# Attention scores from two rounded fp32 parts, two heads above one another in TensorE's array

**Profiler page.** How to read it: one execution, slowest core, us unless ns; L and a number is a source line. 1 busy time by engine, 2 the same in 40 slices (tenths; PEclk the granted TensorE clock), 3 DMA queues, 4 the chain that set the end, 5 groups by cost and what they waited for, 6 DMA issues and landing times.

```text
span 687.5 us, 11115 instructions
## 1 busy us (share of the span) xinstructions
PE 650.8 (95%) x4145; PEld 340.8 (50%) x4145; DVE 483.5 (70%) x884; ACT 384.4 (56%) x513; POOL 119.4 (17%) x196
## 2 busy tenths in 40 slices
PE   1989999999999989999999999999999899999997
PEld 1877443334334324433433333444342588888886
DVE  5777889999899858898998898984431384434343
ACT  3575445464666556665766666577779743333331
POOL 4544142402003101102110102023020200000000
PEclk9999999899999989999999999999999999999999
DMA  6767149100005900000870000400000000000000
GB/s 217 253 194 221 47 55 116 16 1 2 2 2 64 118 4 2 2 2 1 97 89 2 1 1 3 138 1 2 1 2 1 1 0 1 31 1 31 0 31 31
DMA packets 24407, 30.64 MB, mean 45 GB/s; under 512 B 2924, under 2 KB 21776, under 8 KB 24360
## 3 DMA queue, kind: packets, MB, share of 16 engines
q1 hardware_dynamic: 24360, 30.01, 21.2%
HBM read 21.32 MB, written 8.39 MB: 43 GB/s over the span
## 4 chain that ended last, share of the span: by engine, by line
PE 81%; ACT 6%; DVE 5%; DMA 4%; SPq 2%; issue 1%; POOL 0%; DVEq 0%; ACTq 0%
PE psA L1188 17%; PE psS L1155 16%; PE psT L1059 15%; PE psT L1170 15%; ACT PR L772 4%; DMA QA<-mrows 3%; PE psA L1223 3%; PE psS L1223 3%; DVE pmax L883 3%; PE psS L1059 3%; PE psS L1153 2%; PE psT L1110 1%; PE psT L1112 1%; PE psS L1252 1%; PE psA L1059 1%
## 5 line engine op out<-in xcount | busy, mean ns | idle before, releaser
L883 DVE TENSOR_REDUCE pmax<-psS 128x1 f32<-128x512 f32 (+3 forms) x560 | 340.1, 668 | 44.0 <-PE psS L1155 41.7
L772 ACT ACTIVATE PR<-psT 128x1024 f32<-128x1024 f32 (+3 forms) x320 | 271.0, 896 | 151.2 <-PE psT L1170 150.3
L1155 PE MATMUL psS<-KA,QA 96*128 96x512 bf16 (+2 forms) x832 | 184.4, 311 | 2.5 <-DVE pmax L883 1.5
L1170 PE MATMUL psT<-QA,KA 99*128 99x512 bf16 (+3 forms) x640 | 164.5, 352 | 8.1 <-DMA QA<-mrows 4.3
L1188 PE MATMUL psA<-PR,VG 128*32 128x512 f32 (+3 forms) x1280 | 149.8, 542 | 0.1
L1155 PEld LDWEIGHTS psS<-KA,QA 96*128 96x128 bf16 x832 | 65.6, 98 | 128.5 <-DVE pmax L883 84.1
L1170 PEld LDWEIGHTS psT<-QA,KA 99*128 99x128 bf16 x640 | 56.2, 99 | 81.9 <-ACT PR L772 30.4
L642 POOL TENSOR_SCALAR_AFFINE_SELECT PR<-PR 128x512 f32<-128x512 f32 x64 | 41.0, 640 | 200.3 <-ACT PR L772 198.3
L986 DVE SCALAR_TENSOR_TENSOR hf<-psT,cols,sg 128x512 f32<-128x512 f32 x32 | 24.0, 749 | 50.6 <-ACT sg L741 50.6
L741 ACT ACTIVATE sg<-psT,cols 128x512 f32<-128x512 f32 x32 | 22.0, 687 | 53.8 <-PE psT L1059 53.8
L1059 PE MATMUL psT<-X2h,UGh 128*128 (+1 forms) x128 | 50.5, 395 | 1.2 <-DVE UGl L977 1.2
(11 more groups left out here) (136 smaller groups left out, 675.4 us busy)
## 6 DMA issues: line engine op xcount, KB each, us to landing
scr<-parts SPq DMA_DIRECT2D x16, 384.0 KB, 3.1
QA<-scr SPq DMA_DIRECT2D x18, 256.0 KB, 13.6
KA<-scr SPq DMA_DIRECT2D x18, 256.0 KB, 15.7
xin<-L_attn_X SPq DMA_DIRECT2D x4, 512.0 KB, 5.8
X<-L_attn_X SPq DMA_DIRECT2D x1, 2048.0 KB, 7.9
out<-yst SPq DMA_DIRECT2D x4, 512.0 KB, 2.8
QA<-scr SPq DMA_DIRECT2D x24, 64.0 KB, 2.9
KA<-scr SPq DMA_DIRECT2D x24, 64.0 KB, 2.9
```

The source lines that it names most:

```text
L772: nc.scalar.activation(PR[:, u % PRING, h:h + EH, off:BW], psT[:, slot:slot + EH, off:BW], ACT.Exp, scale=float(DH) ** -0.5).then_inc(t_re ...
L883: nc.vector.tensor_reduce(pmax[:, (i // TPB) % 2, i % TPB, heads[0]:heads[-1] + 1, slot], psS[:, S_BANK[S_NO[s]], 0:len(heads) * width] .r ...
L1155: last = nc.tensor.matmul(bank[:, m * width:(m + 1) * width], QA[0:ROWS, g % 2, h, i * P:(i + 1) * P], KA[0:ROWS, g % 2, h, k0:k0 + width] ...
L1170: last = nc.tensor.matmul(psT[:, T_NO[s] % TRING * EH + m, off:BW], KA[0:ROWS + MROWS, g % 2, h + m, j * P:(j + 1) * P], QA[0:ROWS + MROWS ...
```

**Timings so far.**

| | before |
|---|---|
| median of three (us) | 689.8 |
| lowest, highest (us) | 688.7, 692.36 |
| span of the profiled execution (us) | 687.5 |
| TensorE busy (us) | 650.8 |
| VectorE busy (us) | 483.5 |
| ScalarE busy (us) | 384.4 |
| GpSimd busy (us) | 119.4 |

**Reference program.**

```python
Q, K, V = split_heads(Xn @ Wq + bq), split_heads(Xn @ Wk + bk), split_heads(Xn @ Wv + bv)
scores = jnp.einsum('bhqd,bhkd->bhqk', Q, K) / jnp.sqrt(jnp.float32(D_HEAD))
scores = jnp.where(causal, scores, -jnp.inf)
AV = jnp.einsum('bhqk,bhkd->bhqd', jax.nn.softmax(scores, axis=-1), V)
x = x + merge(AV) @ Wo + bo
x = fwht(layernorm(x) * SU_ug) / SCALE
x = jax.nn.silu(x @ W_gate.T * s_gate) * (x @ W_up.T * s_up)
out = x_res + (fwht(x * SU_dp) / SCALE) @ W_down.T * s_down
```

**Modification.** Q and K are split into two fp32r parts (rounded fp32) instead of three bf16 ones, with three slots of 16 rows and two rows for the maximum: 50 rows for one head. Even heads lie in partitions 0 to 49, odd ones in 64 to 113, and the matmuls of a pair are issued one after the other to different banks. Parts, operands and the rows of the maximum are 4 bytes wide; ScalarE's second and GpSimd's third part fall away. A maximum job fills two banks (one per half), its diagonal is in the same job, with the mask added in four half-height bf16 matmuls, and one reduction reads both banks (288 reductions instead of 560). The second scores go to three single banks, with one exponential for each head. The scheduler's estimates follow.

```diff
-Q_SLOTS = (0, 0, 0, 1, 1, 2)
-K_SLOTS = (0, 1, 2, 0, 1, 0)
+HALF = P // 2
+PAIRS = HG // 2
+Q_SLOTS = (0, 0, 1)
+K_SLOTS = (0, 1, 0)
-MROWS = 3
+MROWS = 2
-SRING = 3
-TRING = 4 // EH
+SRING = 2
+TRING = 3
...
 def max_jobs(i):
     full, rem = divmod(i, TPB)
-    jobs = [("diag", (0, 1, 2, 3), i * P, P, 0)]
-    per = BW // (rem * P) if rem else 0
-    for h in range(0, HG, per) if rem else ():
-        jobs.append(("part", tuple(range(h, h + per)), full * BW, rem * P, 1))
+    width = (rem + 1) * P
+    per = min(PAIRS, BW // width)
+    jobs = [(tuple(range(p, p + per)), full * BW, width, 0, True) for p in range(0, PAIRS, per)]
     for f in range(full):
-        for h in range(HG):
-            jobs.append(("part", (h,), f * BW, BW, 2 + f))
+        for p in range(PAIRS):
+            jobs.append(((p,), f * BW, BW, 1 + f, False))
...
-        QA, _ = put("QA", [P, 2, HG, SEQ], bf16, a_ops)
-        KA, _ = put("KA", [P, 2, HG, SEQ], bf16, a_ops + 2 * HG * SEQ * 2)
+        QA, _ = put("QA", [P, 2, PAIRS, SEQ], f32r, a_ops)
+        KA, _ = put("KA", [P, 2, PAIRS, SEQ], f32r, a_ops + 2 * PAIRS * SEQ * 4)
...
-        psS = ctx.enter_context(nc.psum_tensor("psS", [P, SRING, BW], f32))
-        psT = ctx.enter_context(nc.psum_tensor("psT", [P, 4, BW], f32))
+        psS = ctx.enter_context(nc.psum_tensor("psS", [P, 2 * SRING, BW], f32))
+        psT = ctx.enter_context(nc.psum_tensor("psT", [P, TRING, BW], f32))
...
-                    nc.scalar.activation(PR[:, u % PRING, h:h + EH, off:BW], psT[:, slot:slot + EH, off:BW],
-                                         ACT.Exp, scale=float(DH) ** -0.5).then_inc(t_read, 1)
+                    for m in range(2):
+                        n = T_NO[s + (m,)]
+                        act.wait_ge(t_filled, n + 1)
...
+                        nc.scalar.activation(PR[:, u % PRING, 2 * p + m, off:BW], psT[:, n % TRING, off:BW],
+                                             ACT.Exp, scale=float(DH) ** -0.5).then_inc(t_read, 1)
...
-                nc.vector.tensor_reduce(pmax[:, (i // TPB) % 2, i % TPB, heads[0]:heads[-1] + 1, slot],
-                                        psS[:, S_BANK[S_NO[s]], 0:len(heads) * width]
-                                        .rearrange("p (h n) -> p h n", n=width),
+                nc.vector.tensor_reduce(pmax[:, (i // TPB) % 2, i % TPB, 2 * pairs[0]:2 * pairs[-1] + 2, slot]
+                                        .rearrange("p (r m) -> p m r", m=2),
+                                        psS[:, bank:bank + 2, 0:len(pairs) * width]
+                                        .rearrange("p m (r n) -> p m r n", n=width),
                                         axis=AX.X, op=ALU.max).then_inc(s_read, 1)
...
-                if kind == "diag":
-                    nc.tensor.matmul(bank, identb[:, :], mask[:, :, :], start=True, stop=False)
-                for m, h in enumerate(heads):
-                    last = nc.tensor.matmul(bank[:, m * width:(m + 1) * width],
-                                            QA[0:ROWS, g % 2, h, i * P:(i + 1) * P],
-                                            KA[0:ROWS, g % 2, h, k0:k0 + width],
-                                            start=(kind != "diag"),
-                                            stop=(kind != "diag" or m == len(heads) - 1))
+                for n, p in enumerate(pairs):
+                    for m in range(2):
+                        at = slice(m * HALF, m * HALF + ROWS)
+                        last = nc.tensor.matmul(bank[m][:, n * width:(n + 1) * width],
+                                                QA[at, g % 2, p, i * P:(i + 1) * P],
+                                                KA[at, g % 2, p, k0:k0 + width],
+                                                start=(n == 0), stop=(not diag and n == len(pairs) - 1))
+                if diag:
+
+                    for swap in range(2):
+                        for m in range(2):
+                            at = slice(m * HALF, (m + 1) * HALF)
+                            last = nc.tensor.matmul(
+                                bank[m].rearrange("p (r n) -> p r n", n=width)[:, :, width - P:width],
+                                (identb, identsw)[swap][at, :], (mask, masksw)[swap][at, 0:len(pairs), :],
+                                start=False, stop=bool(swap))
                 last.then_inc(s_filled, 1)
 
             def exp_scores(s):
...
-                for m in range(EH):
-                    last = nc.tensor.matmul(
-                        psT[:, T_NO[s] % TRING * EH + m, off:BW],
-                        KA[0:ROWS + MROWS, g % 2, h + m, j * P:(j + 1) * P],
-                        QA[0:ROWS + MROWS, g % 2, h + m, b * BW + off:(b + 1) * BW],
-                        start=True, stop=True)
-                last.then_inc(t_filled, 1)
+                for m in range(2):
+                    at = slice(m * HALF, m * HALF + ROWS + MROWS)
+                    nc.tensor.matmul(psT[:, T_NO[s + (m,)] % TRING, off:BW],
+                                     KA[at, g % 2, p, j * P:(j + 1) * P],
+                                     QA[at, g % 2, p, b * BW + off:(b + 1) * BW],
+                                     start=True, stop=True).then_inc(t_filled, 1)
```

More of the change, by code:

```diff
@@ L111, in plan @@
     units = [(g, b, j) for g in range(GROUPS) for b in range(BLOCKS) for j in range(TPB * (b + 1))]
-    expq = [u + (h,) for u in units for h in range(0, HG, EH)]
+    expq = [u + (p,) for u in units for p in range(PAIRS)]
     avq = list(units)
@@ L150, in plan @@
             steps.append(st)
[L151 to L154, removed]
+            pairs, _, width, _, diag = max_jobs(st[2])[st[3]]
+            cols = len(pairs) * width
+            t += (cols + diag * len(pairs) * 2 * P) / 2400
+            dve = max(dve, t + TO_READER) + 2 * cols / 960 + 0.1
             s_read.append(dve + TO_PE)
@@ L161, in plan @@
         elif kind == "exp":
-            g, b, j, h = expq.pop(0)
+            g, b, j, p = expq.pop(0)
             w = BW - max(j - TPB * b, 0) * P
[L164 to L168, removed]
+            t += w / 2400
+            steps.append(("exp", g, b, j, p))
+            for _ in range(2):
+                act = max(act, t + TO_READER) + w / 1200 + 0.13
+                t_read.append(act + TO_PE)
+            if p == PAIRS - 1:
                 exp_at[g, b, j] = act + TO_PE + (1.5 if is_diag(b, j) else 0.0)
@@ L239, with s_last @@
 S_STEPS = [s for s in ORDER if s[0] in ("max", "rowmaxT", "norm", "oT", "oproj", "x2T")]
-T_STEPS = [s for s in ORDER if s[0] in ("exp", "prep")]
+T_STEPS = [x for s in ORDER if s[0] in ("exp", "prep")
+           for x in ([s + (0,), s + (1,)] if s[0] == "exp" else [s])]
 S_NO = {s: n for n, s in enumerate(S_STEPS)}
 T_NO = {s: n for n, s in enumerate(T_STEPS)}
-S_BANK = [n % SRING if s not in TAIL else n % 2 for n, s in enumerate(S_STEPS)]
-S_PREV = [max([m for m in range(n) if S_BANK[m] == S_BANK[n]], default=None) for n in range(len(S_STEPS))]
+S_BANKS = [(2 * (n % SRING), 2 * (n % SRING) + 1) if s not in TAIL else (n % 2,) for n, s in enumerate(S_STEPS)]
+S_BANK = [x[0] for x in S_BANKS]
+S_PREV = [max([m for m in range(n) if set(S_BANKS[m]) & set(S_BANKS[n])], default=None) for n in range(len(S_STEPS))]
+def s_last(bank):
+    return max(n for n, x in enumerate(S_BANKS) if bank in x)
 def t_done(g, b, j):
-    return T_NO["exp", g, b, j, HG - EH] + 1
+    return T_NO["exp", g, b, j, PAIRS - 1, 1] + 1
 def diag_no(g, b, j):
@@ L349, in build @@
         assert n <= a_e + 32 * 1024
-        ones, n = put("ones", [MROWS, SEQ], bf16, a_pr)
-        parts, n = put("parts", [P, PARTS, 3, BW], bf16, n)
-        part_rest, n = put("part_rest", [P, RESTS, BW], f32, n)
+        ones, n = put("ones", [MROWS, SEQ], f32, a_pr)
+        parts, n = put("parts", [P, PARTS, 2, BW], f32r, n)
         assert n <= a_pr + PRING * HG * BW * 4
@@ L402, in build @@
         wa_split = sem("wa_split")
-        qk_proj, part0, bank_read, rest_ready, parts_ready = (sem(n) for n in
-            ("qk_proj", "part0", "bank_read", "rest_ready", "parts_ready"))
+        qk_proj, part0, bank_read = (sem(n) for n in ("qk_proj", "part0", "bank_read"))
+        swapped_in = sem("swapped_in")
         scr_out = [sem(f"scr_out{i}") for i in range(PARTS)]
@@ L466, in _ @@
             sp.dma_start(hadp[:, :], had).then_inc(had_in, 16)
+            sp.wait_ge(consts_ready, 6)
+            for m in range(2):
+                here, there = slice(m * HALF, (m + 1) * HALF), slice((1 - m) * HALF, (2 - m) * HALF)
+                sp.dma_start(identsw[here, :], identb[there, :]).then_inc(swapped_in, 16)
+                sp.dma_start(masksw[here, :, :], mask[there, 0:PAIRS, :]).then_inc(swapped_in, 16)
             sp.wait_ge(ones_ready, 1)
             for par in range(2):
-                for h in range(HG):
-                    sp.dma_start(KA[ROWS:ROWS + MROWS, par, h, :], ones[:, :]).then_inc(ones_in, 16)
+                for m in range(2):
```

(87 more changed lines are left out.)

73 lines of the change are left out of this document (35 added, 38 removed).

**Effect.** The kernel now needs 15.2% more time.

| | before | after |
|---|---|---|
| median (us) | 689.42 | 796.84 |
| lowest, highest (us) | 688.7, 692.36 | 792.01, 817.88 |
| profiled execution, span (us) | 687.5 | 791.9 |
| TensorE busy (us) | 650.8 | 678.9 |
| VectorE busy (us) | 483.5 | 464.8 |

The change made the kernel slower: ratio 1.1519, 95% interval 1.145 to 1.1588, against a forecast of 628 us. One of the four executions after, 817.88 us, ran in a slower state (granted clock 0.844 against 0.877 to 0.891) and is not in the ratio.

What follows compares the result with a forecast made beforehand. The prediction took TensorE to bound the kernel between 80 and 540 us; those 460 us were to become 395 to 400, with about nothing gained elsewhere, giving 628 us, 8 times in 10 between 595 and 672.

Steps and rivals of the forecast that it cites:

- Two heads stream together: Attention scores: two heads at 50 rows each stand above one another, so a pair costs about what one costs.
- Half of the 227 us that all scores hold of the chain, about 115, leaves it: Scores, 80 to 540 us: about 115 us leaves TensorE, which then needs about 345 us of the 460.
- ScalarE 315 us for the exponentials, VectorE 315 us for the maxima, each 340 with its other work: Attention stage: single-bank exponentials raise ScalarE's to some 315 us; VectorE's maxima fall from 340 to about 315.
- The attention stage takes the 340 us of its slowest engine and 55 us for imperfect overlap, 395 to 400: Stretch from 80 to 540 us: three engines at about 340 us plus some 55 us, 395 to 400 for the 460.
- the largest of three sums: Attention stage: work of TensorE about 345 us, ScalarE about 340 and VectorE about 340.
- The clock stays, since it was 1.00 with TensorE nearly idle from 0 to 17 us: TensorE's granted clock: no drop expected from its pauses, as it was 1.00 with 3.24 us busy at the start.
- The other way it could end: matmuls in different rows run one after another, 708 us: Scores: TensorE keeps its 227 us, shallower rings add waits, about 708 us; any slower outcome was given 0.10.
- the shallower rings: Score banks: two double and three single ones instead of two slots of two; in the 708 us case they add waits.

**Why the prediction was wrong.**

The changed kernel took 796.8 us against 689.4 before; the forecast was 628.

**Main cause.** The exponentials' ring (the banks between TensorE, which fills them, and ScalarE, which reads them) went from two slots of two banks to three single ones, while TensorE still fills two banks at a time. With this ring, and one exponential for each head, put into the kernel before with its bf16 operands, the time was 759.5 us, 10.1% or 69 us more. All new banks, with bf16 operands, took 771.6 us (12.0% more). A unit of scores and product without maxima beside it went from 2.09 us on average to 2.7 in all kernels with these three banks: fill a pair, wait 0.59 us for its first exponential, 0.14 to go on, 0.50 for the next pair, 1.00 for the product. Neither engine works through, though ScalarE needs only 2.18 us of it, so the 36 us more that single exponentials cost it aren't what sets this unit's length. Products with V put further behind their exponentials left the unit at 2.69 us and the time at 787.1. Part of the 69 us is a consequence: the maxima, ahead of the late products, waited twice 24 us for the next group's operands, where the kernel before has one such wait of 21 us. A maximum job takes two banks now, one for each half, and that left the exponentials with three. The Trainium skill says, in TensorEngine Tiling (Array Packing), "Gotcha 1: PSUM Pressure", that different row tiles write to different banks; no run here tries them in one.

**Second cause.** From 80 to 640 us the granted clock was 0.84 after the change, 0.99 before it. Idle matmuls in TensorE's waits brought the whole kernel's clock from 0.88 to 0.966 and its time from 796.8 to 752.2 us, so the low clock cost some 44 us or more. In these kernels the pauses alone didn't do it: with the same three banks before ScalarE and bf16 operands the clock was 0.974, and 1.00 from 500 to 600 us, where the changed kernel shows 0.73 with units as long. Every kernel with the new operands and no idle matmuls has a clock of 0.84 to 0.90, whatever its banks; every one with bf16 operands 0.958 or more. So it fell where pauses met score work cut in half; whether half the rows or the other type does it, no run parts. The Trainium skill, TensorE: Matmul & The Clock Gate, section "A second HAM failure mode: psum-queue depth-cycling", tells of a kernel whose short idles between groups of matmuls made the clock swing; the changed kernel agrees (0.99 from 600 to 610 us, 0.50 from 610 to 620), the bf16 one with the same pauses from 500 to 600 us doesn't.

The steps of the prediction, one by one:

- *Two heads stream together.* Right. In the changed kernel two 512-column matmuls in different rows add 0.24 us to the chain (302.43 us), where two of before add 0.43 (first line, of the kernel before):

```profile
301.17 0.43 PE psT L1170 x2
...
302.43 0.24 PE psS L1149 x2
302.67 0.99 PE psA L1190 x8
```

- *Half of the 227 us that all scores hold of the chain, about 115, leaves it.* Wrong: some 21 us left. The scores for the maxima fell from 18% of 687.5 us to 10% of 791.9 (124 to 79 us). The scores for the exponentials rose from 15% to 16% (103 to 127 us): each pair is now waited for, so it costs some 0.5 us with what it takes to get to ScalarE, not its 0.24 of streaming, and part of them ran at the lower clock.
- *ScalarE 315 us for the exponentials, VectorE 315 us for the maxima, each 340 with its other work.* Right: 306.7 and 321.2, and from 80 to 640 us they are busy 325 and 343 in all. But the working of the second was off: the two rows it names (682 ns at 512 columns, 550 at 384) give some 0.15 us for each instruction saved, not 0.09; measured were 0.07 (19 us for 272).
- *The attention stage takes the 340 us of its slowest engine and 55 us for imperfect overlap, 395 to 400.* This is the term that failed. It treated the banks as a loss in depth, added to the largest of three sums. They are a lock: in each unit one exponential (0.59 us) and the hand-over (0.14) add to TensorE's 1.98, where they should overlap. The stage (80 to about 645 us) took some 565 us, 225 above the 340 instead of 55; the low clock is in these 225 too.
- *The clock stays, since it was 1.00 with TensorE nearly idle from 0 to 17 us.* Wrong. That stretch was no evidence for pauses in the middle of the kernel. The trace before had better: from 240 to 250 us, where TensorE was busy only 6.59 us, it showed 0.66:

```profile
240.00:250.00 10.00, 6.59 (x29) 1.97 (x29) 3.13 (x6) 3.42 (x4) 0.00 (x0) 0.66 0.13 14
```

- *The other way it could end: matmuls in different rows run one after another, 708 us.* That mechanism didn't occur. Its second half, that the shallower rings add waits, was the cause. The 708 us leave some 18 for such waits; with bf16 operands and only the exponentials' banks changed they cost 69, nearly four times that.

What the halved score work is worth can only be bounded. With all new banks and a clock of 0.97 in both, the kernel with bf16 operands took 771.6 us and the changed one with idle matmuls 752.2: 19 us, the latter's idle work included. The new operands with the old banks took 744.7 us: 52 less than the changed kernel, with units of 1.97 us again, which bears out the main cause, but still 8.0% more than before. There the pairs of the maxima had come apart (225 us of TensorE instead of 139) and the clock was 0.896; what each of the two cost stays open. With the halves kept together in three banks before VectorE it was 793 to 810: the same lock, on VectorE, and a clock of 0.85 to 0.87. With half of each reduction left out, and some idle matmuls in, the new operands on the old banks reached 693.6 us, so VectorE's maxima bind too; no kernel with the new operands was faster than the one before.

**What to carry to other kernels.**

Count the banks in units of what one fill takes: a ring of three banks filled two at a time is one and a half slots deep, and producer and reader take turns. Before a change that makes the busiest engine faster, write down the cycle of one unit with its waits, fill, read and hand-over, and compare that with the sum of the slowest engine. Half the work on TensorE with pauses left between cost its clock too, here; a look at how the clock stood in the kernel's own waits is worth more than its start.

**What the runs showed of the hardware.**

- Adding 228 idle matmuls made a kernel 5.6% faster (796.8 to 752.2 us), with the granted clock at 0.966 instead of 0.881.
- In the kernel with the new operands, the old banks and idle matmuls before lone maximum jobs, a half-height fp32r matmul of 512 columns followed by a full-height bf16 one kept TensorE 0.43 us, where the same matmul inside a run of pairs adds 0.12. The Trainium skill, TensorEngine Tiling (Array Packing), "Key Properties", says that a change of tiling mode drains TensorE; the 0.2 us beyond streaming agree with it, though no run here separates them from other costs of the hand-over.
- Reading two banks with one reduction saved VectorE 19 us (340.1 us in 560 instructions, 321.2 in 288).
